# Graph attention, two layers, on eight cores: the last half load in quarters, an own pass moved ahead, and a new order in the last unit's chain

## The diff under test

Half a group becomes the unit of an own set. The two steps of group 6's first half become an own pass of their own behind unit 7, so the last own pass has 6 steps: the second half of group 6, the first half of group 7 (these four have their masks ahead of the last unit's chain, but for one plus mask) and the last unit's two (`BEHIND`). The last half load comes in two transfers of 128 KB, its masks are made by quarters, and its rows step is two calls. Masks are counted apart for minus and plus, each engine having its own order. The last unit's pass drains the minus piece first, under the plus matmuls. Its inverse root is a square root of ACT and a reciprocal of DVE. All parts of the last unit are split by DVE (plus) and POOL (minus), and its signs come behind its exponential. The last own pass takes minus ahead of plus; the filling in of rows without neighbours moves to POOL.

```diff
-OWN_SETS = ((0, 1), (2, 3), (4,), (5,), (6, 7))
-OWN_AFTER = (2, 4, 5, 6)
+OWN_SETS = ((0, 4), (4, 8), (8, 10), (10, 12), (12, 13), (13, 16))
+OWN_AFTER = (2, 4, 5, 6, 7)
+PASS_PIECES[-2:] = [HALF_PIECES[1][::-1], PIECES[2:] + PIECES[:2]]
...
+SIGN_ORDER = [*BEFORE, FINAL - 4, FINAL, FINAL - 3, FINAL + 1, FINAL - 2, FINAL - 1, FINAL + 2, FINAL + 3, *BEHIND]
+MINUS_ORDER = [*BEFORE, FINAL, FINAL + 1, FINAL - 4, FINAL - 3, FINAL + 2, FINAL - 2, FINAL - 1, FINAL + 3, *BEHIND]
+PLUS_ORDER = [*BEFORE, FINAL, FINAL - 4, FINAL + 1, FINAL - 3, FINAL - 2, FINAL + 2, FINAL - 1, FINAL + 3, *BEHIND]
...
+                if last:
+                    quarter = half // 2
+                    for i, loaded in ((2, quarter_loaded), (3, half_loaded[n - GROUPS * BATCHES])):
+                        pool.dma_start(to[:, i * quarter:(i + 1) * quarter],
+                                       rows[i * P // 4:(i + 1) * P // 4, :]
+                                       .rearrange("(k r) (c x) -> (r c) k x", r=4, c=4)).then_inc(loaded, 16)
...
 # PE
-                if t == FINAL + GROUP_STEPS - 1:
+                if t == FINAL + 2:
                     pe.wait_ge(h_copied, h_before(LAST_UNIT))
                     transpose(LAST_UNIT)
-                    project(LAST_UNIT, 1)
...
+                if t == FINAL + 2:
+                    step(t, visits(t)[:2])
+                    project(LAST_UNIT, 1)
+                    step(t, visits(t)[2:])
+                elif t == FINAL - 1:
+                    step(t, quarter=0)
+                    step(t, quarter=1)
...
 # ACT, behind the signs of FINAL + 3
-            for t in range(FINAL + AHEAD, FINAL + AHEAD + HALF // SB):
-                sign(t)
+            nc.scalar.activation(warm[:, :], ones[:, 0:1], ACT.Sqrt)
+            copy_first(LAST_UNIT)
             nc.scalar.activation(tmp[:, bs, 0:F], x_sb[:, of_unit(LAST_UNIT), :], ACT.Square).then_inc(squared, 1)
             nc.scalar.copy(xt1[...], acc[:, OTHER, BANK // 2:]).then_inc(xt_copied, 1)
-            sign(t, range(SB // 2))
-            group_exps(LAST_UNIT)
-            sign(t, range(SB // 2, SB))
-            nc.scalar.copy(plus[:, :, 0, :], stage[:, 0, bs, :]).then_inc(last_plus, 1)
-            nc.scalar.copy(minus_1[:, parts_of_unit(LAST_UNIT), 0, :], stage[:, 1, bs, :]).then_inc(last_minus, 1)
-            sign(t + 1, range(SB // 2))
-            nc.scalar.copy(plus[:, :, 1, :], stage[:, 0, bs, :]).then_inc(last_plus, 1)
-            sign(t + 1, range(SB // 2, SB))
+            nc.scalar.activation(small[:, 3, bs], small[:, 2, bs], ACT.Sqrt).then_inc(deviation_made, 1)
+            nc.scalar.activation(warm[:, :], ones[:, 0:1], ACT.Exp)
+            group_exps(LAST_UNIT)
+            for t in BEHIND:
+                sign(t)
+            nc.scalar.copy(sums[1][:, :], acc[:, OTHER, 0:FE]).then_inc(sum_kept, 1)
...
 # DVE, the last unit
-            add_parts(u)
-            scale(u)
+            tt(to_minus, to_minus, part(minus_piece, 1), ALU.add).then_inc(acc_free, 1)
+            link(tt(tmp[:, bs, :], stage[:, 1, bs, :], wide(fac[:, 1, of_unit(u)], FE, blocks=HALF), ALU.mult))
+            nc.vector.reduce_sum(kept(stage, plus_piece), all_parts(plus_piece), AX.X).then_inc(acc_free, 1)
+            link(tt(num[:, bs, :], stage[:, 0, bs, :], wide(fac[:, 0, of_unit(u)], FE, blocks=HALF), ALU.mult))
+            link(tt(num[:, bs, :], num[:, bs, :], tmp[:, bs, :], ALU.add))
             centre(y[:, bs, :], rows_before(u), bs).then_inc(rows_ready, 1)
-            make_minus(FINAL + AHEAD)
-            make_plus(FINAL + AHEAD)
+            make_plus(FINAL + 3)
             dve.wait_ge(squared, 1)
-            mean_square(bs)
-            inverse_root(*rows_root(bs))
-            keep_h(GROUPS - 1, 1)
-            exponents_of_unit(u)
-            make_minus(FINAL + AHEAD + 1)
-            make_plus(FINAL + AHEAD + 1)
+            link(nc.vector.reduce_sum(small[:, 0, bs], o[:, bs, :], AX.X))
+            ts(small[:, 2, bs], small[:, 0, bs], 1.0 / F, EPS, ALU.mult, ALU.add).then_inc(variance_made, 1)
+            dve.wait_ge(deviation_made, 1)
+            link(nc.vector.reciprocal(small[:, 3, bs], small[:, 3, bs]))
+            square_error(*rows_root(bs)[:3])
+            # other_uv, exponents, then h1
             multiply_plus(u)
-            # rest and third part here, first and second part copied by ACT, masks of the last two steps between
+            split_plus(u)
+            for t in BEHIND:
+                make_minus(t)
+                make_plus(t)
-            keep_sum(1)
-            mean_if_alone(1, sums_1[:, 0, :, :], own_alone[:, :], whole)
```

More of the change, by code:

```diff
@@ L88 @@
 STEPS = [(n, kind, g, s) for n, (kind, g) in enumerate(PASSES)
-         for s in range(STEPS0 * UNITS[g][2] // GB if kind == "rows" else GROUP_STEPS * len(OWN_SETS[g]))]
+         for s in range(STEPS0 * UNITS[g][2] // GB if kind == "rows" else (OWN_SETS[g][1] - OWN_SETS[g][0]) * HALF // SB)]
 FIRST = [min(t for t, step in enumerate(STEPS) if step[0] == n) for n in range(len(PASSES))]
@@ L132 @@
 FREED_FIRST = (GROUPS * BATCHES) % ADJ_SLOTS
[L133 to L138, removed]
+BEFORE, BEHIND = range(FINAL - AHEAD), range(FINAL + AHEAD, len(STEPS))
+SIGN_ORDER = [*BEFORE, FINAL - 4, FINAL, FINAL - 3, FINAL + 1, FINAL - 2, FINAL - 1, FINAL + 2, FINAL + 3, *BEHIND]
+MINUS_ORDER = [*BEFORE, FINAL, FINAL + 1, FINAL - 4, FINAL - 3, FINAL + 2, FINAL - 2, FINAL - 1, FINAL + 3, *BEHIND]
+PLUS_ORDER = [*BEFORE, FINAL, FINAL - 4, FINAL + 1, FINAL - 3, FINAL - 2, FINAL + 2, FINAL - 1, FINAL + 3, *BEHIND]
+SIGNS_BY = {t: place + 1 for place, t in enumerate(SIGN_ORDER)}
+MINUS_BY, PLUS_BY = ({t: place + 1 + (place >= order.index(FINAL - 1)) for place, t in enumerate(order)}
+                     for order in (MINUS_ORDER, PLUS_ORDER))
 SCALE, ALONE, DIVIDE, CENTRE, VARIANCE, GUESS, CUBE, SQUARE, NORMALISE = 3, 5, 6, 8, 10, 11, 12, 13, 21
@@ L321, in adjacency @@
             _, kind, g, s = STEPS[t]
[L322 to L326, removed]
+            batch, j = divmod((own_step(g, s) if kind == "own" else s) * SB, JB)
+            if kind == "own" or g == 0:
                 tile = own_adj[:, batch, j:j + SB, :]
@@ L346, in parts_of_unit, with own_step @@
             return slice(k % OWN_GROUPS * GB + block, k % OWN_GROUPS * GB + block + blocks)
+        def own_step(g, s):
+            return OWN_SETS[g][0] * HALF // SB + s
         def own_unit(g, s):
             k = own_group(g, s)
-            return k if k < WHOLE else WHOLE + (k - WHOLE) * 2 + s % GROUP_STEPS * SB // HALF
+            return k if k < WHOLE else WHOLE + (k - WHOLE) * 2 + own_step(g, s) % GROUP_STEPS * SB // HALF
         def own_group(g, s):
-            return OWN_SETS[g][s // GROUP_STEPS]
+            return own_step(g, s) // GROUP_STEPS
         def last_own_of(k):
-            return LAST[PASS_OF["own", [k in groups for groups in OWN_SETS].index(True)]]
+            return LAST[PASS_OF["own", [2 * k + 1 < halves for _, halves in OWN_SETS].index(True)]]
         def uv_of(k):
@@ L421, in load @@
                     return
-                half = JB * GN // 2
+                half, last = JB * GN // 2, n == GROUPS * BATCHES - 1
                 for i, loaded in enumerate((adj_loaded[n % LOADS], half_loaded[n - GROUPS * BATCHES])):
+                    if i == 1 and last:
+                        break
                     pool.dma_start(to[:, i * half:(i + 1) * half],
@@ L528, in _ @@
             pool.tensor_tensor(sum_parts[1][:, :], sum_parts[1][:, :], pair[:, 0, :], ALU.add).then_inc(sum_in, 1)
[L529 to L538, removed]
+            pool.wait_ge(sum_kept, 2)
+            pool.tensor_tensor(sums_1[:, 1, :, :], wide(own_alone[:, :], FE), wide(sums[1][:, :], FE, 1), ALU.mult)\
+                .then_inc(alone_added, 1)
+            pool.wait_ge(alone_added, 1)
+            pool.tensor_tensor(sums_1[:, 0, :, :], sums_1[:, 0, :, :], sums_1[:, 1, :, :], ALU.add)\
+                .then_inc(alone_added, 1)
+            pool.wait_ge(alone_added, 2)
+            pool.wait_ge(minus_scaled, 1)
+            pool.tensor_tensor(tmp[:, :, :], tmp[:, :, :], sums_1[:, 0, :, :], ALU.add).then_inc(sums_added, 1)
         @block.sync
@@ L563, in _, with visits, step @@
                 .then_inc(stat_out, 1)
-            def step(*steps):
-                n, kind, g, _ = STEPS[steps[0]]
+            def visits(t):
+                n, kind, g, _ = STEPS[t]
+                pieces = range(len(PASS_PIECES[n]))
+                return pieces[::-1] if (kind, g) == ("rows", LAST_UNIT) and t < LAST[n] - 1 else pieces
+            def step(t, only=None, quarter=None):
+                n, kind, g, s = STEPS[t]
                 plus, minus = (plus_1, minus_1) if kind == "own" else (plus_0, minus_0)
[L569 to L573, removed]
+                wide_by = step_blocks(t)
+                if kind == "rows":
+                    pe.wait_ge(parts_ready, 2 * (s * wide_by // GB + 1))
+                if t == 0:
```

(106 more changed lines are left out.)

71 lines of the change are left out of this document (31 added, 40 removed).

## The program it belongs to

```python
def layer0(x, adj, a):                       # a: 128 x 1
    e = x @ a[:64] + (x @ a[64:]).T          # 8192 x 8192
    e = where(e > 0, e, 0.2 * e)
    att = softmax(where(adj > 0, e, -9e15), axis=1)
    return relu(att @ x)

def layer1(x, adj, W, a):
    h = x @ W                                # 8192 x 64
    e = leaky_relu(h @ a[:64] + (h @ a[64:]).T, 0.01)
    att = softmax(where(adj > 0, e, -1e12), axis=1)
    return elu(att @ h)

x = layernorm(x + layer0(x, adj, a0))        # over 64 features
x = layernorm(x + layer1(x, adj, W, a1))
```

## Where the time went without the edit

| what | before |
| --- | --- |
| median of 3 runs | 857.83 us (857.31 to 859.21) |
| profiled execution, its own time | 858.4 us |
| span of its slowest core (core 5) | 856.6 us |
| spans of the 8 cores | 852.9 to 856.6 us |
| busy PE / ACT / DVE / POOL | 723.4 / 672.3 / 640.6 / 162.9 us |
| chain that ended last | DMA 50%, PE 24%, DVE 20% |
| last rows step's matmuls end | 822.2 us |
| last unit's centred rows ready (L958) | 827.2 us |
| last unit's projection ends (L631) | 830.5 us |
| last unit's exponential (L773), one sign before it (L750, 1.15 us) | starts at 832.86 us |
| output sent (L545) | 853.29 us |

### Profiler output for the unedited kernel

The page is one execution under the profiler, slowest core; times in us unless marked ns, Lnnn a source line. Parts: engine busy times, 40 slices in busy tenths (PEclk is TensorE's granted clock), DMA queues, the critical chain, the costliest instruction groups (busy, mean ns, idle before and its releaser), DMA issues.

```text
span 856.6 us, 21883 instructions; the slowest of 8 cores (852.9 to 856.6 us)
## 1 busy us (share of the span) xinstructions
PE 723.4 (84%) x9383; PEld 693.3 (81%) x9383; DVE 640.6 (75%) x1131; ACT 672.3 (78%) x788; POOL 162.9 (19%) x222
## 2 busy tenths in 40 slices
PE   2799898878788879999798879999888999977993
PEld 0688897778678779999687868999888999976993
DVE  5999967665764557976676567886589988857897
ACT  3877787766767679889777768889888899997952
POOL 4876301002101020102010020110201202011011
PEclk9899999999999999999999999999999999999997
DMA  8999999999999999999999999999999999999800
GB/s 147 85 86 84 85 85 85 84 86 84 85 86 86 85 84 87 86 85 86 87 86 85 87 85 85 85 86 86 85 87 86 87 85 86 84 88 81 75 4 12
DMA packets 21120, 71.00 MB, mean 83 GB/s; under 512 B 3616, under 2 KB 3744, under 8 KB 20896
## 3 DMA queue, kind: packets, MB, share of 16 engines
q0 software_dynamic: 19008, 67.12, 94.4%
q1 hardware_dynamic: 1472, 2.36, 0.9%
q10 hardware_dynamic: 544, 0.13, 0.1%
HBM read 270.66 MB, written 0.26 MB: 316 GB/s over the span
## 4 chain that ended last, share of the span: by engine, by line
DMA 50%; PE 24%; DVE 20%; issue 4%; POOL 1%; ACT 1%; DVEq 0%; SPq 0%; POOLq 0%; ACTq 0%
DMA adj_sb<-adj_t 48%; PE acc L602 23%; DVE minus_sb L870 5%; DVE plus_sb L877 5%; DMA x_sb<-x_rows 1%; DVE stage L918 1%; DVE stage L935 1%; DVE minus L884 1%; PE acc L646 1%; DVE stage L892 1%; DVE uv L1166 0%; DVE sums L925 0%; DVE adj_sb L877 0%; DVE stage L949 0%; ACT minus_sb L750 0%
## 5 line engine op out<-in xcount | busy, mean ns | idle before, releaser
L750 ACT ACTIVATE minus_sb<-u_rows,uv 128x1024 int8<-128x1024 f32 (+1 forms) x640 | 574.7, 969 | 94.9 <-PE acc L602 84.3
L602 PE MATMUL acc<-plus,plus_sb 128*128 128x195 bf16 x4480 | 435.5, 250 | 96.4 <-DVE plus_sb L877 83.7
L602 PEld LDWEIGHTS acc<-plus,plus_sb 128*128 128x128 fp8e4 x4480 | 382.2, 98 | 120.4 <-issue 115.0
L602 PE MATMUL acc<-minus,minus_sb 128*128 128x130 f16 x4544 | 312.7, 221 | 0.9 <-DVE stage L909 0.9
L602 PEld LDWEIGHTS acc<-minus,minus_sb 128*128 128x128 fp8e4 x4544 | 286.0, 98 | 1.5 <-DVE stage L909 1.1
L870 DVE TENSOR_TENSOR minus_sb<-minus_sb,adj_sb 128x1024 int16<-128x1024 int16 x224 | 159.6, 713 | 134.5 <-DMA adj_sb<-adj_t 101.7
L877 DVE TENSOR_TENSOR plus_sb<-adj_sb,minus_sb 128x1024 int16<-128x1024 int16 x224 | 155.4, 694 | 35.1 <-PE acc L602 13.3
L420 POOL DMA_DIRECT2D adj_sb<-adj_t x108 | 55.9, 518 | 575.6 <-DVE plus_sb L877 560.9
L750 ACT ACTIVATE minus_sb<-u_rows,other_uv 128x1024 int8<-128x1024 f32 x48 | 51.8, 1142 | 8.2 <-PE acc L602 5.5
L870 DVE TENSOR_TENSOR minus_sb<-minus_sb,own_adj 128x1024 int16<-128x1024 int16 x60 | 49.1, 825 | 6.0 <-ACT minus_sb L750 3.7
L877 DVE TENSOR_TENSOR plus_sb<-own_adj,minus_sb 128x1024 int16<-128x1024 int16 x56 | 40.6, 725 | 1.7 <-PE acc L602 0.6
(11 more groups left out here) (178 smaller groups left out, 395.1 us busy)
## 6 DMA issues: line engine op xcount, KB each, us to landing
adj_sb<-adj_t POOLq DMA_DIRECT2D x108, 512.0 KB, 33.7
own_adj<-adj_t POOLq DMA_DIRECT2D x16, 512.0 KB, 35.6
adj_sb<-adj_t POOLq DMA_DIRECT2D x8, 256.0 KB, 32.2
x_sb<-x_rows SPq DMA_DIRECT2D x1, 1024.0 KB, 12.5
x_sb<-x_rows SPq DMA_DIRECT2D x1, 768.0 KB, 7.8
x_sb<-x_rows SPq DMA_DIRECT2D x1, 256.0 KB, 5.1
out<-stage SPq DMA_DIRECT2D x1, 256.0 KB, 2.9
a_row<-a_row ACTq DMA_DIRECT2D x1, 64.0 KB, 5.7
```

What stands on the lines that cost most here:

```text
L602: ins = nc.tensor.matmul(acc[:, bank + b // per_bank, place:place + cols], masks[:, j, column:column + P], parts[:, first + j, :, :].rearr ...
L750: ins = nc.scalar.activation(rows_view(t, minus_slot(t))[:, j, :], row, ACT.Sign, bias=v)
```

## Expected

The adjacency stream was taken to bound the kernel until about 818 us, then one chain of DVE, PE and ACT. Gaining 3.9 us, losing 0.3 us and a little for clashes gave about 3.4 us: 854.4 us, range 852.4 to 857.3 us.

## Measured

Change in run time: -0.3%.

The kernel after took 856.19 us (median of 13 runs, 853.41 to 859.43), the kernel before beside it 858.05 us (13 runs, 857.07 to 859.38). The ratio is 0.997 with a 95% interval of 0.9959 to 0.9982: 0.3% faster. That is 2.6 us of 858; it is formed over all runs, and the two medians alone lie 1.9 us apart.

The account below looks back on a forecast made before the run.

Parts of the forecast that it names:

- Extra work ahead of 818 us costs nothing, the last rows step ends 0.3 us later: Ahead of the stream's end: two more own steps hide under the loads if engines catch up; 0.3 us lost.
- The feared lag: Slower case, 0.08: ACT and PE carry some 5 us of own-pass lag into the last rows steps; about 860 us.
- The quarters of the last load let DVE begin earlier: At the last load, for which the last masks waited 0.42 us: quarters let DVE begin earlier; no separate saving given.
- Draining the minus sums under the plus matmuls saves 0.3 us: Behind the last rows step: draining the minus piece under the plus matmuls saves about 0.3 us.
- One mask less ahead of the variance saves 0.7 us, ACT's square root 0.8 us, and the exponential and the split no longer wait: Chain behind the stream: these savings bring the last parts from 837.62 us to near 833.3 us.
- The last masks come 2.8 us sooner: Behind the exponential: ACT's four signs last until about 835.3 us; last masks come near 836.8 us, before 839.58 us.
- The sums come near 842 us, since the drains take as long as before: End of the last own pass: sums added near 842 us, before 845.87 us, with drains unchanged; 3.9 us gained.
- A little for clashes between DVE and POOL: Deduction from the gain for DVE and POOL disturbing each other; the prediction gave only "a little".

## Looking back

### Why the prediction was right, and where it was not

The prediction was 854.4 us, 3.4 us less than before; measured were 856.19 us and 0.3% less: 2.6 us by the ratio over all runs, 1.9 us between the medians. The main cause, shown: the tail behind the adjacency stream, from the last rows mask to the output, went from 34.14 to 31.41 us (means of eight cores). Two things made it shorter. The last unit's parts no longer wait behind masks and signs of steps that can come later: with those of one step put ahead of the exponential again, the parts came 3.20 us later, the tail was 34.04 us and the kernel 0.14% slower than before. And two own steps that would otherwise stand in the tail were done ahead, under the loads: with them put back behind the exponential, the tail was 36.06 us and the kernel 0.43% slower than before.

- "Extra work ahead of 818 us costs nothing, the last rows step ends 0.3 us later": right in its mechanism. DVE's waits for loads went from 10.0 - 11.9 us to 1.2 - 2.7 us. The last rows masks ended 0.18 us later and the matmuls of this step 0.53 us earlier (means of eight cores that lie up to 5 us apart, so the 0.3 us can't be checked). With the two steps computed nowhere the ratio to the kernel before stayed 0.997. The feared lag did come in part: little wait for loads is left, and no core waits for the last one. It just didn't reach the end.
- "The quarters of the last load let DVE begin earlier": of no effect, and worth nothing in the sum. DVE came to the last load without a wait. With one transfer and one mask pair again it waited 0.31 to 0.37 us on four of eight cores, but PE was behind it and busy all the time, and the ratio was 0.9973, as with quarters (0.997).
- "Draining the minus sums under the plus matmuls saves 0.3 us": this failed beside the quarters. From the end of the last rows step on PE to the centred rows it took 5.04 us before, 5.39 us after, and 4.74 us with the last load whole, since quarters let the minus matmuls end only 0.68 us ahead of the plus matmuls and not 1.39 us. That the way from the last rows mask to the centred rows still fell from 8.05 to 7.68 us is luck for this term: PE ended the step 2.29 us behind that mask, for 3.01 us before.
- "One mask less ahead of the variance saves 0.7 us, ACT's square root 0.8 us, and the exponential and the split no longer wait": right. From the centred rows to the last parts it went from 10.42 to 6.35 us: 0.72 us by the mask, 0.87 us by the square root (from the start of the last sum of squares to the end of the root DVE took 2.63 us before and 1.76 us after; the table load of 1.28 us behind it delayed nothing), and 2.5 us by the rest. With the first stretch the parts came 4.44 us sooner behind the last rows mask, where 4.3 us were forecast.
- "The last masks come 2.8 us sooner": more than that, 3.64 us, measured from the last rows mask.
- "The sums come near 842 us, since the drains take as long as before": this is the step that failed. From the last mask to the last sum it priced 5.2 us, which is the drains alone. The kernel before took 6.29 us there: 1.02 us until the drains began, in which DVE copied the node sum and filled in rows without neighbours, and 5.27 us of drains. The change moves that work to ACT and POOL, but the time is now a wait: the kernel after takes 7.20 us. DVE waits 1.39 us for PE, which still has to end a plus visit and to do a node sum and a minus visit, and then drains for 5.81 us, as its scaling of the minus sums takes 1.25 us for 0.70 us before, beside POOL's addition. So 2.73 us of the tail were gained and not 3.9 us: this stretch took 2.0 us more than priced, and the masks that came 0.84 us sooner than forecast hid a part of it, which is luck.
- "A little for clashes between DVE and POOL", 0.2 us in the sum: too small. With POOL's work there cut down, the split was 0.79 us and the scaling 0.55 us shorter, and the tail 29.61 us. The Trainium skill, "SBUF — State Buffer", section "Who interferes with whom", says that a VectorE instruction with two SBUF inputs contends with a GpSimd instruction that reads SBUF; by that rule the subtractions and the scaling are slowed and the sums from PSUM are not, and the traces agree: the scaling took 1.25 us beside POOL and 0.70 us without, the subtractions 0.63 and 0.52 us for 0.47 and 0.43 us, while the two PSUM reductions before the scaling took 1.31 us in both. The two casts of the split have one input, and they too were longer beside POOL (0.59 and 0.64 us for 0.39 and 0.30 us).
- What the prediction didn't see: taking minus ahead of plus in the last own pass keeps the gain. With plus first again the ratio was 0.9994. The kernel before had plus first too, but eight steps in this pass, and behind the last rows mask PE had no idle gap over 0.46 us. With six steps PE idles 1.48 us ahead of its last two, and with plus first 2.32 us; then the granted clock fell there on six of eight cores from 2.4 GHz to 1.2 GHz, which made the last steps 1.6 us longer, and on the two where it held the tail was 31.4 us, as after the change. After the change it held on all eight (last mask to PE's end 2.94 to 2.95 us).

Left open: the own pass moved ahead with the whole old chain left as it was wasn't run, so how the gain divides between the two isn't known; that quarter transfers would help where DVE does wait for the last load wasn't tried; nor was the square root put back alone, whose price is read from two traces. Why the same gap brought the clock down on some cores and not on others stays open too.

### What to carry to other kernels

Behind the end of a stream, only what the last data need should stand in their chain; masks and signs that later steps need come behind it, and whole steps that need nothing of it belong under the loads, as long as the engines' waits for loads add up to more than they cost. Count the waits per engine first: here some 11 us of them took in two steps and a drain, and hardly 2 us are left, so a further step might no longer be free (not run). Before a transfer is cut into smaller ones, look whether the engine that ends the step last waits for it at all: here TensorE was busy anyway, and the finer order of its matmuls made the way behind them 0.65 us longer. And price the order of an engine's last visits by the idle gap that it leaves on TensorE, not by the sum of durations alone.

### What the runs showed of the hardware

- The granted clock held at 1.00 over an idle gap of TensorE of 1.48 us (on all eight cores) and fell with one of 2.32 us (on six of eight) and one of 3.3 us (on five of eight), and in the 10 us before these gaps TensorE had no other over 1.1 us; at 0.50 (1.2 GHz) 16 minus matmuls then took 1.9 us for 1.1 us, and 16 plus matmuls up to 2.82 us for 1.53 us.
- A cast of 128x260 from SBUF to SBUF took 0.59 and 0.64 us on DVE beside POOL's products and subtractions, 0.39 and 0.30 us with most of POOL's work gone.
- A change of ACT's tables from square root to exponential and the first use took 1.5 us (1.28 us for the load, 0.20 us for the activation), with the needed exponential right behind it.
